# Regrouping the blocks of a graph kernel's first sweep: 12 gathered and 5 dense per turn, six targets per dense chunk

**Profiler page.** How to read it: one execution, slowest core, us unless ns; L and a number is a source line. 1 busy time by engine, 2 the same in 40 slices (tenths; PEclk the granted TensorE clock), 3 DMA queues, 4 the chain that set the end, 5 groups by cost and what they waited for, 6 DMA issues and landing times. The chain is left out here.

```text
span 4058.1 us, 63400 instructions
## 1 busy us (share of the span) xinstructions
PE 3160.5 (78%) x14944; PEld 2100.0 (52%) x14944; DVE 1872.0 (46%) x5768; ACT 771.0 (19%) x2103; POOL 2857.7 (70%) x2879
## 2 busy tenths in 40 slices
PE   6787877878788787855777778777787777777778
PEld 5454545555455554533555555555555555555457
DVE  7444444444444444465444444444444444444443
ACT  4211121211211112125111111111111111111110
POOL 2677777777777777715777777777777777777772
PEclk8899989989899998975888887888878888888889
DMA  5433333333333333335333333333333333333335
GB/s 179 123 100 100 98 100 99 99 100 99 100 99 99 101 98 100 99 124 164 106 106 107 107 107 107 107 107 107 106 107 107 107 107 107 107 106 108 106 107 159
DMA packets 237630, 443.58 MB, mean 109 GB/s; under 512 B 90540, under 2 KB 141808, under 8 KB 237468
## 3 DMA queue, kind: packets, MB, share of 16 engines
q0 software_dynamic: 135552, 370.33, 31.7%
q1 hardware_dynamic: 95408, 66.46, 5.7%
q10 hardware_dynamic: 6636, 6.40, 0.5%
HBM read 410.33 MB, written 32.64 MB: 109 GB/s over the span
## 5 line engine op out<-in xcount | busy, mean ns | idle before, releaser
L1104 POOL DMA_INDIRECT rows<-h_tab,idx x1612 | 1607.4, 997 | 496.7 <-issue 439.4
L722 POOL DMA_INDIRECT rows<-g_tab,idx x1212 | 1182.3, 975 | 430.0 <-issue 361.5
L1135 PE MATMUL bank<-rows,work 128*128 128x256 f32 x3232 | 1088.6, 496 | 447.4 <-DMA rows<-h_tab,idx 444.0
L1135 PEld LDWEIGHTS bank<-rows,work 128*128 128x128 f32 x3232 | 767.8, 249 | 654.6 <-issue 522.8
L1200 DVE TENSOR_TENSOR scratch<-scratch,fc 128x256 f32<-128x256 f32 x406 | 173.3, 427 | 893.7 <-ACT scratch L1161 893.1
L743 PE MATMUL bank<-big,work 128*128 128x256 f32 x2450 | 582.2, 387 | 0.0
L743 PEld LDWEIGHTS bank<-big,work 128*128 128x128 f32 x2450 | 449.0, 190 | 57.4
L733 PE MATMUL bank<-big 128*128 128x392 f32 x800 | 370.3, 598 | 129.2 <-DVE big L908 120.6
L1171 ACT ACTIVATE work<-bank 128x64 f32<-128x64 f32 x404 | 90.5, 224 | 1607.2 <-PE bank L1135 1607.2
L1115 PE MATMUL bank<-scratch 40*128 40x256 f32 x812 | 323.5, 482 | 7.8 <-PEq L1406 7.3
L1192 DVE TENSOR_TENSOR work<-work,scratch 128x512 f32<-128x512 f32 x405 | 281.0, 694 | 72.7 <-DVE work L1186 72.7
(11 more groups left out here) (175 smaller groups left out, 2324.2 us busy)
## 6 DMA issues: line engine op xcount, KB each, us to landing
rows<-h_tab,idx POOLq DMA_INDIRECT x1612, 2.8
rows<-g_tab,idx POOLq DMA_INDIRECT x1212
scratch<-in_emb_rows SPq DMA_DIRECT2D x101, 80.0 KB
xh_tab<-rows SPq DMA_DIRECT2D x25, 256.0 KB, 2.2
g_tab<-big SPq DMA_DIRECT2D x25, 256.0 KB, 2.4
big<-xh_tab SPq DMA_DIRECT2D x5, 1280.0 KB, 14.2
x_tab<-rows SPq DMA_DIRECT2D x25, 256.0 KB, 2.1
h_tab<-rows SPq DMA_DIRECT2D x25, 256.0 KB, 2.2
```

What stands on the lines that cost most here:

```text
L722: pool.indirect_dma_start(out=m.rows[:, a, j, :], out_offset=None, in_=m.g_tab, in_offset=bass.IndirectOffsetOnAxis(ap=m.idx[:, q, J * a + ...
L1104: pool.indirect_dma_start(out=m.rows[:, a, j, :], out_offset=None, in_=m.h2_tab, in_offset=bass.IndirectOffsetOnAxis(ap=m.idx[:, q, J * a ...
L1135: last = nc.tensor.matmul(sums[b], m.sel[:, b, j, :, :].rearrange("p c n -> p (c n)"), m.rows[:, a, j, :], start=(j == 0), stop=(j == J - 1))
```

**Starting point.**

| what | before |
|---|---|
| measured time, median of 3 (lowest to highest) | 4059.59 us (4056.24 to 4060.07) |
| profiled execution: time / span | 4060.0 / 4058.1 us |
| TensorE matmul busy | 3160.5 us (78%) |
| GpSimd busy | 2857.7 us (70%) |
| VectorE busy | 1872.0 us (46%) |
| ScalarE busy | 771.0 us (19%) |
| mean granted TensorE clock, of full speed | 0.851 |

**Reference program.**

```python
h = jnp.maximum(_layernorm(x, axis=-1), 0.0)
...
msgs = edge_vals[:, None] * x[edge_src]          # x is h here, edge_vals is edge_weight
agg = jax.ops.segment_sum(msgs, edge_dst, num_segments=N)
y = agg + eps_weight * x
h = jax.nn.relu(_batchnorm(y @ w1.T, gamma1, beta1))
...
deg = jnp.maximum(jax.ops.segment_sum(jnp.ones(dst.shape, jnp.float32), dst, num_segments=6250), 1.0)
```

**Change tried.** A turn of sweep one gets 17 blocks, 12 gathered and 5 dense, so there are 23 turns and a last one of 12 gathered blocks alone. That makes 288 gathered blocks in place of 303 and 460 dense chunks in place of 400. A dense chunk has 6 targets in place of 8: a look-up has 294 columns (was 392), and the matrix that `multiply` loads has 120 columns (was 128). Each lookup slot has 5 chunks (was 4). VectorE makes masks five blocks ahead into six buffers; the masked weights stay two ahead, and in a lookup slot the one-hots come before the mask. The columns of the next turn's chunks are copied in slot 4. The number of rounds of sweep one is worked out apart from that of sweep two, from spans below 6 and below 32.

```diff
-DENSE = 4
-GATHERED = MACRO - DENSE
+DENSE, GATHERED = 5, 12
+TURN1 = DENSE + GATHERED
+TURNS1 = REAL_SB // TURN1
+assert REAL_SB == TURNS1 * TURN1 + GATHERED
+RUNS = (TURNS1 + 1) * GATHERED
 CHUNKS = DENSE * J
-WD = 8
+WD = 6
+DENSE_SCALE = 5.334
+AHEAD = 5
+MASKS = 6
...
-        look_ups = {u: range(4 * u, 4 * u + 4) for u in range(4)}
+        look_ups = {u: range(5 * u, 5 * u + 5) for u in range(4)}
         products = {u: range(6 * u - 24, 6 * u - 18) for u in range(4, 11)} | {11: range(42, NTILES)}
-        additions = {u: range(2 * u - 8, 2 * u - 6) for u in range(4, 12)}
+        additions = {u: range(5 * u // 2 - 10, 5 * (u + 1) // 2 - 10) for u in range(4, 12)}
...
 # TensorE, at the end of a step
-                pe.wait_ge(sel_ready, sb_of(r, i, u) + 2)
+                pe.wait_ge(mask_ready, sb_of(r, i, u) + 2)
                 pe.sem_inc(mark_pe, 1)
-                count_edges((u + 1) % SLOTS)
+                count_edges(0 if u == TURN1 - 1 or last_turn(i) and u == GATHERED - 1 else u + 1)
...
 # VectorE, a step
-                if u == 0:
-                    groups = 1 if last_turn(i) else QUADS
-                    if not last_turn(i):
-                        for k, src in enumerate((m.code, m.w8[:, :])):
-                            nc.vector.tensor_copy(m.cols[:, k, :], src[:, bass.ds(i * CHUNKS, CHUNKS)])
...
+                if not last_turn(i):
+                    if u == 0:
+                        dve.wait_ge(cols_ready, r * (TURNS1 + 1) + i + 1)
+                    for c in look_ups.get(u, ()):
+                        look_up(r, i, c)
                 dve.wait_ge(count_ready, g + 1)
                 dve.sem_inc(mark_d, 1)
-                select(t + 2, (u + 2) % SLOTS, g + 2, gathered(i, (u + 2) % MACRO))
...
-                for c in look_ups.get(u, ()):
-                    look_up(r, i, c)
+                v, t = beyond(i, u + AHEAD)
+                mask(t, v, g + AHEAD)
+                v, t = beyond(i, u + 2)
+                if v < GATHERED:
+                    select(t - SB if last_turn(i) and t >= SB else t, v, g + 2)
...
+                if u == 4:
+                    dve.wait_ge(build_ready, chunk_of(r, i, CHUNKS) + 2)
+                    dve.sem_inc(mark_d, 1)
+                    columns(i + 1)
...
+            def mask(t, u, count):
+
                 rel = m.rel[:, bass.ds(t, 1), :].rearrange("p t j -> p (t j)")
-                nc.vector.tensor_tensor(m.maskb[:, slot], m.iota[:, :].unsqueeze(1).to_broadcast([P, J, W]),
+                nc.vector.tensor_tensor(m.maskb[:, u % MASKS], m.iota[:, :].unsqueeze(1).to_broadcast([P, J, W]),
                                         rel.unsqueeze(2).to_broadcast([P, J, W]), ALU.is_equal).then_inc(mask_ready, 1)
+
+            def select(t, u, count):
+
                 dve.wait_ge(mask_ready, count + 1)
...
+                w = m.w_edge[:, bass.ds(t * J, J)]
+                nc.vector.tensor_tensor(m.sel0[:, u % SLOTS], m.maskb[:, u % MASKS], w.unsqueeze(2).to_broadcast([P, J, W]),
+                                        ALU.mult).then_inc(sel_ready, 1)
+
+            def beyond(i, u):
+
+                end = GATHERED if last_turn(i) else TURN1
+                return (u, i * TURN1 + u) if u < end else (u - end, SB + u - end if last_turn(i) else i * TURN1 + u)
+
+            def columns(i):
+
+                for k, src in enumerate((m.code, m.w8[:, :])):
+                    last = nc.vector.tensor_copy(m.cols[:, k, :], src[:, bass.ds(i * CHUNKS, CHUNKS)])
+                last.then_inc(cols_ready, 1)
```

More of the change, by code:

```diff
@@ L32 @@
 LAST_SB = SB - TURNS * MACRO
-assert LAST_SB == SLOTS and TURNS * MACRO * SB_EDGES <= E
+assert LAST_SB == SLOTS
 GROUPS = SB // SLOTS
-RUNS = TURNS * GATHERED + LAST_SB
-CHUNKS = DENSE * J
-ALL_CHUNKS = TURNS * CHUNKS
-WD = 8
+DENSE, GATHERED = 5, 12
+TURN1 = DENSE + GATHERED
+TURNS1 = REAL_SB // TURN1
+DENSE_SB = TURNS1 * DENSE
+assert REAL_SB == TURNS1 * TURN1 + GATHERED
+QUADS1 = GATHERED // SLOTS
+GROUPS1 = -(-TURN1 // SLOTS)
+ALL_GROUPS = TURNS1 * GROUPS1 + QUADS1
+RUNS = (TURNS1 + 1) * GATHERED
+CHUNKS = DENSE * J
+ALL_CHUNKS = TURNS1 * CHUNKS
+WD = 6
+DENSE_SCALE = 5.334
+AHEAD = 5
+MASKS = 6
 W = 32
@@ L53 @@
 NEIGHBOURS = 16.0
-DST_TILES = -(-SB // P)
-TILE_TURNS = P // MACRO
+DST_TILES = -(-RUNS // P) + -(-DENSE_SB // P)
+DENSE_TILE = DST_TILES - 1
+assert DENSE_TILE * P >= RUNS and DENSE_SB <= P and DST_TILES * P >= SB
+TILE_ROWS = tuple(min(P, RUNS - P * k) for k in range(DENSE_TILE)) + (DENSE_SB,)
 f32, i32, bf16 = mybir.dt.float32, mybir.dt.int32, mybir.dt.bfloat16
@@ L116, in __init__ @@
         self.thresh = self.work[:, 1024:1024 + KROUND]
-        self.src_i = self.work[:, 2048:2048 + ALL_CHUNKS].bitcast(i32)
-        self.low_i = self.work[:, 2560:2560 + ALL_CHUNKS].bitcast(i32)
-        self.high_i = self.work[:, 3072:3072 + ALL_CHUNKS].bitcast(i32)
+        self.passed = self.work[:, 3712:3712 + KROUND]
+        self.src_i = self.work[:, 2176:2176 + ALL_CHUNKS].bitcast(i32)
+        self.low_i = self.work[:, 2688:2688 + ALL_CHUNKS].bitcast(i32)
+        self.high_i = self.work[:, 3200:3200 + ALL_CHUNKS].bitcast(i32)
         self.rows = sb("rows", [P, SLOTS, J, D])
@@ L129, in __init__ @@
         self.cols = sb("cols", [P, 2, CHUNKS])
[L130 to L134, removed]
+        self.window = sb("window", [P, ALL_GROUPS])
+        self.window_hi = sb("window_hi", [P, ALL_GROUPS])
+        self.window_lo = sb("window_lo", [P, ALL_GROUPS])
+        self.window_at = sb("window_at", [P, 2, GROUPS1])
+        self.window_i = sb("window_i", [P, 3, ALL_GROUPS], i32)
         self.in_quad = sb("in_quad", [P, 1])
@@ L320, in tables @@
                     for k in range(DST_TILES):
-                        rows = min(P, SB - P * k)
-                        sp.dma_start(m.dst_f[0:rows, k, :].bitcast(i32), dst_rows[P * k:P * k + rows, :]).then_inc(dst_in[k], 16)
+                        rows = TILE_ROWS[k]
+                        sp.dma_start(m.dst_f[0:rows, k, :].bitcast(i32), dst_rows[sum(TILE_ROWS[:k]):sum(TILE_ROWS[:k]) + rows, :]).then_inc(dst_in[k], 16)
                 if at(i, 4):
@@ L426, in aside @@
                     nc.vector.tensor_reduce(m.spanmax[:, :], spans[:, 0:DST_TILES * P], AX.X, ALU.max)
-                    nc.vector.tensor_scalar_min(m.base_bc[:, :], bases[:, 0:DST_TILES * P], float(NPAD - W)).then_inc(spans_read, 1)
+                    runs, dense = bases[:, 0:RUNS], bases[:, P * DENSE_TILE:P * DENSE_TILE + DENSE_SB]
+                    by_turn = m.base_bc[:, 0:TURNS1 * TURN1].rearrange("p (i u) -> p i u", u=TURN1)
+                    whole = TURNS1 * GATHERED
+                    nc.vector.memset(m.base_bc[:, REAL_SB:], 0.0)
+                    nc.vector.tensor_scalar_min(m.base_bc[:, TURNS1 * TURN1:REAL_SB], runs[:, whole:], float(NPAD - W))
+                    nc.vector.tensor_scalar_min(by_turn[:, :, 0:GATHERED], runs[:, 0:whole].rearrange("p (i u) -> p i u", u=GATHERED),
+                                                float(NPAD - W))
+                    nc.vector.tensor_scalar_min(by_turn[:, :, GATHERED:], dense.rearrange("p (i u) -> p i u", u=DENSE),
+                                                float(NPAD - W)).then_inc(spans_read, 1)
+                    nc.vector.memset(m.window[:, :], 0.0)
                     places = m.deg_lo[:, 0:2 * W].rearrange("p (s n) -> p s n", s=2)
@@ L432, in aside @@
                 if at(i, DST_TILES + 6):
[L433 to L436, removed]
+                    by_turn = m.base_bc[:, 0:TURNS1 * TURN1].rearrange("p (i u) -> p i u", u=TURN1)
+                    to_turn = m.window[:, 0:TURNS1 * GROUPS1].rearrange("p (i q) -> p i q", q=GROUPS1)
+                    for a in range(SLOTS):
+                        part = slice(W * a, W * (a + 1))
+                        n = len(range(a, TURN1, SLOTS))
+                        nc.vector.tensor_scalar(to_turn[part, :, 0:n], by_turn[part, :, a::SLOTS], m.in_quad[part, 0:1], None, ALU.add)
+                        last = nc.vector.tensor_scalar(m.window[part, TURNS1 * GROUPS1:], m.base_bc[part, TURNS1 * TURN1 + a:REAL_SB:SLOTS],
+                                                       m.in_quad[part, 0:1], None, ALU.add)
                     link(last)
@@ L445, in aside @@
                     dve.wait_ge(spread, 2)
+                    link(nc.vector.tensor_scalar(m.passed, m.thresh, m.spanmax[:, 0:1], None, ALU.is_le))
+                    nc.vector.tensor_reduce(m.rounds_f[:, 1:2], m.passed, AX.X, ALU.add)
                     link(nc.vector.tensor_reduce(m.spanmax8[:, :], spans[:, :], AX.X, ALU.max))
-                    link(nc.vector.scalar_tensor_tensor(m.spanmax[:, :], m.spanmax8[:, :], float(W // WD), m.spanmax[:, :],
+                    link(nc.vector.scalar_tensor_tensor(m.spanmax[:, :], m.spanmax8[:, :], DENSE_SCALE, m.spanmax[:, :],
                                                         ALU.mult, ALU.max))
[L449 to L458, removed]
```

(144 more changed lines are left out.)

159 lines of the change are left out of this document (72 added, 87 removed).

**Forecast.** After the change the gathers, not TensorE's chain, were to set sweep one's turn at about 61.4 us; sweep one falls from 1594 to 1473 us, 121 less, the rest stays, giving 3939 us, between 3920 and 3985.

**Outcome.** Change in run time: -2.6%.

The changed kernel takes 3955.66 us (median of four runs, 3951.05 to 3959.2) where the kernel before took 4059.83 us beside it: ratio 0.9743, 95% interval 0.9727 to 0.976, or 104 us less. The forecast was 3939 us, between 3920 and 3985. The profiled execution of the kernel after took 3959.2 us with a span of 3957.4 us.

What follows compares the result with a forecast made beforehand.

Steps and rivals of the forecast that it cites:

- the gathers lay just below TensorE's chain: Sweep one before the change: gathers need 60.8 us of a 63.14 us turn, 2.3 us below TensorE's chain with its waits.
- the waits for late one-hots and masks would mostly go: TensorE's waits in sweep one, 151.6 us in some 24 turns or 6.4 us a turn, should mostly go.
- the time would fall by 81 to 135 us: Sweep one: 135 us less with gathers alone (1459 us), 81 less with the turn unchanged (1513 us); 121 expected.
- The forecast had put it at 60.8: GpSimd in sweep one: 48 gathers of a turn at 1.266 us each need 60.8 us.
- the chain then falls to about 57 to 59 us, below the gathers, and the gathers set the turn: TensorE's chain per turn of sweep one falls to about 57 to 59 us, so the gathers set the turn.
- The fifth dense block adds under 1 us.: TensorE's chain in a turn of sweep one: one more count and a small degree product, under 1 us.
- Twenty look-ups at three quarters are 13.8 us where 16 took 14.7.: Look-ups of a turn: three quarters of 0.919 us, 20 times, is 13.8 us where 16 took 14.7.
- 47 us of products saved: TensorE's products in sweep one: 49 cost 23.3 us a turn, so two turns fewer save 47 us.
- The forecast's turn was 61.4 us: Sweep one after the change: a turn of about 61.4 us, as row slots still hold gathers up in lookup slots.
- sweep one before: Sweep one before the change, 25 turns of 63.14 us plus 12 gathers of 1.266 us: 1594 us.

**Why the prediction was right, and where its mechanism was wrong.**

**The main cause.** TensorE's chain, its work and its waits for VectorE, set a turn before and sets it after. The new order on VectorE takes some 5 us of waits out of a turn (67.3 to 68.0 us with the old order), the regrouping puts about 4 us of work and waits in, and so 17 blocks now take 62.6 us where 16 took 63.7. Two turns fewer save 127 us and 1.1 us less in each of the other 23 save 25; the twelve gathered blocks that are left for the end cost 46. That makes 106 us, and 104 were measured. Neither half does it alone: with the order put back, the regrouped kernel took 4057.49 us, the same as before (ratio 0.9994, 0.9984 to 1.0003); with the order alone on the old grouping it took 4005.95 us, 55 us less, and stopped there because TensorE then waited for gathered rows (65.5 us, 4.0 before).

**What was right.** The forecast said that the gathers lay just below TensorE's chain, that the waits for late one-hots and masks would mostly go, and that the time would fall by 81 to 135 us. The waits for one-hots and masks fell from 143.1 us (98.9 and 44.2) to 46.8 in the same stretch. The second limit is real: with nine of 49 products left out, 4.3 us of work, the turn fell by only 1.1 us, to 61.5, with TensorE waiting for rows. The forecast had put it at 60.8.

**The step that failed: "the chain then falls to about 57 to 59 us, below the gathers, and the gathers set the turn".** With a quarter of the gathers left out, the turn stayed at 62.8 us, and the kernel lost only 16.6 us, in its first turn and behind its last. The chain had not fallen below the gathers. Three terms of the sum were mis-sized, and the places are seen by cutting a turn at TensorE's own steps. The first row of each view is the tail, from the product that turns the last pair's sums to the first look-up; the second is the look-ups; the third the products (us, busy of TensorE, its weight loads, VectorE, ScalarE, GpSimd, granted clock, DMA share, GB/s). One turn of the kernel after:

```profile
1071.47:1080.03 8.56, 3.40 (x37) 2.09 (x37) 4.14 (x17) 0.50 (x2) 6.43 (x8) 0.66 0.34 102
1080.03:1101.16 21.13, 18.68 (x98) 10.38 (x99) 11.86 (x34) 9.82 (x22) 16.10 (x17) 0.89 0.36 104
1101.16:1134.13 32.97, 30.24 (x205) 21.81 (x205) 13.93 (x54) 1.68 (x5) 24.56 (x26) 1.00 0.34 99
```

and one of the old grouping with the new order:

```profile
1052.58:1059.11 6.53, 2.57 (x31) 1.66 (x31) 3.48 (x13) 0.51 (x2) 4.82 (x6) 0.68 0.37 102
1059.11:1078.65 19.54, 18.82 (x91) 8.99 (x91) 10.46 (x30) 8.73 (x18) 14.97 (x16) 0.84 0.37 103
1078.65:1113.80 35.15, 30.46 (x207) 22.64 (x204) 12.65 (x50) 1.64 (x5) 26.92 (x28) 1.00 0.36 102
```

Means over 20 turns or more, cut at the same steps in the starts of each trace, in us (the last row from an execution 15 us above its median):

| kernel | tail | look-ups | products | turn |
|---|---|---|---|---|
| before | 8.9 | 21.7 | 33.0 | 63.7 |
| old grouping, new order | 6.5 | 19.0 | 35.7 | 61.3 |
| after | 8.5 | 21.1 | 33.0 | 62.6 |
| new grouping, old order | 10.7 | 24.3 | 33.0 | 68.0 |

- *"The fifth dense block adds under 1 us."* It adds 8.56 - 6.53 = 2.0 us to the tail, and 2.0 in the means. The fifth block closes a fifth group of degrees, and TensorE's product for it waits for VectorE once more, 32.7 us in 21 turns (TensorE's timeline, and the group's row for 240 to 1,560 us):

```profile
1076.55 0.64 PE L843 MATMUL bank<-deg_lo,deg_hiw 128*50 128x128 f32 x2 [3.35 <-DVE deg_hiw L995]
1077.11 0.27 PE L821 MATMUL bank<-ones_b,maskb 128*32 128x1 bf16 x4
1078.94 0.63 PE L843 MATMUL bank<-deg_lo,deg_hiw 32*50 32x128 f32 x2 [1.56 <-DVE deg_hiw L995]
...
L843 PE MATMUL bank<-deg_lo,deg_hiw 32*50 32x128 f32 x42 | 13.3, 417 | 32.7 <-DVE deg_hiw L995 32.7
```

- *"Twenty look-ups at three quarters are 13.8 us where 16 took 14.7."* The stage of the look-ups did not shrink by 0.9 us; it grew, by 21.13 - 19.54 = 1.6 us in these turns and 2.1 in the means. This is the largest of the three errors. A look-up fell to 0.746 us and not to 0.689, which is 1.1 us a turn. Another 1.4 is waiting: between 240 and 1,560 us TensorE waits 46.8 us for one-hots, where with the new order on the old grouping it waits 18.5 (second line; the first is the wait of the next item):

```profile
PE bank L812 <- DVE deg_hiw L959: 79.4, 22, 3.8
...
PE bank L736 <- DVE big L922: 18.5, 60, 0.5
```

- *"6.4 us of waits a turn should mostly go."* (The forecast divided 151.6 us by 24 turns; its stretch held some 22, so they were 6.8.) On the old grouping the new order took 5.1 us out of the tail and the look-ups (8.9 + 21.7 to 6.5 + 19.0). Part of the waits came back under another name. TensorE no longer stops for each mask of the tail, and stops instead at the product behind them: between 240 and 1,560 us the wait for the degrees' one-hots rose from 45.5 us to 79.4 with the order alone, and to 103.4 in the kernel after, where the fifth block's 32.7 are part of it. With the tail's degrees left out too, beside the gather left out, the kernel lost another 74.9 us: they are on the chain.

Together: 63.7 - 5.1 + 2.0 + 2.1 = 62.7 us, and 62.6 were measured.

The stage of the products differs by 2.2 us the other way (2.7 in the means): there the old grouping with the new order waits for rows, and the new grouping doesn't.

**Why the number held all the same.** Largely by luck. The forecast's turn was 61.4 us, set just above the gathers; the chain, at 62.6 us and not at 57 to 59, happens to lie only 1.1 us above them. The difference of 1.2 us over 23 turns is 28 us; the actual miss is 16.7 (3955.7 against 3939), mostly because the forecast also took sweep one before 9 us too short (1594 us where the gathers ran for 1602.9), an error the other way.

**The forecast that named one half.** It credited the two turns fewer with 47 us of products saved. That work is saved, but the regrouping alone shows no gain: per turn it costs about 4 us, 23 times, and 46 us at the end for the gathered blocks (53.3 us after the last turn's copy, 7.5 before), against two turns of 63.7. What the regrouping brings is room for the order to work in. On the old grouping the turn of 63.7 us lies only 2.4 above the 61.3 at which the gathers stop it, and the order can save no more than that, 25 times. On the new one the turn with the old order, 67.3 to 68.0 us, lies some 6 us above the 61.5 at which they stopped it, so all that the order saves comes through. That is why the same order is worth 55 us on the old grouping and 102 on the new.

**What to carry to other kernels.**

When two limits of a loop lie within a few per cent, shortening one buys only the distance to the other; measure the second by taking away some of the first's work before pricing a change (here nine products left out gave 1.1 of 4.3 us). A change that brings work and takes waits away should be priced per part and per stage of the loop: here one part alone was worth 0 us, the other 55, and both 104. A wait that a new order removes is only gone if the engine waited for gets to its next duty earlier as well; look at what it does last before the waiting engine needs it.

**What the runs showed of the hardware that was not expected.**

Narrower instructions shrank less than their columns. With 294 columns in place of 392 the copy of a look-up on ScalarE took 453 ns where it took 497, the one-hot on VectorE 471 where it took 505 (means in the sweep), 0.91 and 0.93 of it. Groups of after, 240 to 1,560 us:

```profile
L877 ACT ACTIVATE work<-bank 128x294 f32<-128x294 f32 x420 | 190.4, 453 | 324.5 <-PE bank L768 319.1
...
L958 DVE TENSOR_SCALAR big<-iota_d,cols 128x294 f32<-128x294 f32 x420 | 192.7, 471 | 171.8 <-PE bank L768 153.4 <-issue 13.7
```

Two of these copies and two one-hots stand around each pair of look-ups, so their pace may well set that stage as much as TensorE's; no run took them apart. The Trainium skill, "VectorE: DVE Perf Modes", section "The TRN2 errata — SBUF-src ops pay a fixed extra latency per instruction", gives the cycles of such instructions as a fixed number and a part that goes with the columns. The trace agrees in kind. By the Trainium skill's row there for ScalarE reading PSUM, 172 cycles and one per column at 1.2 GHz, the copies would be an estimated 470 and 388 ns; 497 and 453 were measured, so the copy that writes 49 runs of six columns kept more of its cost than that.

The gathers' pace hardly changed in any run: the median was 957 ns in sweep one of all eight kernels, with about 0.30 us of issue behind each, while the DMA engines were 34 to 37% busy in the windows above. The Trainium skill, "Perfetto Trace Analysis", section "DMA Instruction — SWDGE (GPSIMD)", says that such a record ends when the descriptors are written and not when the data has moved. The trace agrees: in the kernel before, the gathers of sweep two are 997 ns long on average, and a median 2.8 us pass from issue to landing.

The granted TensorE clock was 1.00 in the stretch of products and 0.66 to 0.68 in the tail, where TensorE is idle more than half of the time; the look-ups that follow had 0.84 to 0.89 (the windows above). So part of the look-ups runs at the lower of the two levels, 1.2 GHz. In the turn of the kernel after that was cut above, it is the first five (a window, and rows of TensorE's timeline):

```profile
1080.03:1085.20 5.17, 5.17 (x14) 2.74 (x14) 2.69 (x7) 1.81 (x4) 3.95 (x5) 0.57 0.35 101
...
1080.03 5.13 PE L768 MATMUL bank<-big 128*128 128x294 f32 x10 [0.26 <-DVE big L958]
...
1086.63 1.26 PE L768 MATMUL bank<-big 128*128 128x294 f32 x4
```

At 0.57 a record took 0.51 us, and at 1.00, from 1085.2 us on, 0.31 or 0.32. For ten records that is an estimated 2 us a turn; no run took it away.
